# Differential attention: another order of the plain score units within each half of a turn

### What does this kernel compute?

```python
q1, q2 = (_apply_rope(q1, cos, sin), _apply_rope(q2, cos, sin))
k1, k2 = (_apply_rope(k1, cos, sin), _apply_rope(k2, cos, sin))
s1 = jnp.einsum('bhqd,bhkd->bhqk', q1, k1) * scale
s2 = jnp.einsum('bhqd,bhkd->bhqk', q2, k2) * scale
s1 = jnp.where(causal, neg, s1)
s2 = jnp.where(causal, neg, s2)
a1 = jax.nn.softmax(s1, axis=-1)
a2 = jax.nn.softmax(s2, axis=-1)
attn = a1 - lam.astype(dtype)[None, :, None, None] * a2
out = jnp.einsum('bhqk,bhkd->bhqd', attn, v)
```

### What was edited?

The score units of a half stood in one order for both halves: four units of 128, 256, 384 and 512 columns (i = 0 to 3), then two each of 320, 384, 448 and 512 (i = 4 to 7). Now each half has an order of its own. In columns, unit by unit:

| | columns |
|---|---|
| before, each half | 128 256 384 512 320 320 384 384 448 448 512 512 |
| after, units 0 to 11 | 448 448 512 512 512 256 128 320 384 384 320 384 |
| after, units 12 to 23 | 448 512 512 448 512 256 320 384 128 320 384 384 |

Every score unit stays in its half. The wait for the third count of `packT_ready` (the second half of kT) moves from unit 4 to unit 0.

```diff
-    SCORE_UNITS = ((0, 0, 4), (1, 0, 4), (2, 0, 4), (3, 0, 4)) + tuple((i, c, 2) for i in (4, 5, 6, 7) for c in (0, 2))
+    N0, N1, N2, N3 = [(i, 0, 4) for i in range(4)]
+    W = [(i, c, 2) for i in (4, 5, 6, 7) for c in (0, 2)]
+    SCORE_UNITS = ((W[4], W[5], W[6], N3, W[7], N1, N0, W[0], N2, W[2], W[1], W[3]),
+                   (W[4], W[6], N3, W[5], W[7], N1, W[0], N2, N0, W[1], W[2], W[3]))
@@ maxima
-                i, c0, n = SCORE_UNITS[k]
+                i, c0, n = SCORE_UNITS[half][k]
@@ scores
-                i, c0, n = SCORE_UNITS[k]
+                i, c0, n = SCORE_UNITS[half][k]
...
                 if u == 0:
-                    pe.wait_ge(packT_ready, B * 4 + 2)
+                    pe.wait_ge(packT_ready, B * 4 + 3)
                 if k == 0:
                     pe.wait_ge(q_block_in[half], B * 64 + 64)
-                if u == 4:
-                    pe.wait_ge(packT_ready, B * 4 + 3)
```

### Where does the old version spend its time?

One profiled execution on the slowest core, in us unless ns is written; L12 is line 12 of the kernel. 1 busy time (PEld: TensorE's weight loads), 2 busy tenths in 40 slices (PEclk: granted clock), 3 DMA queues, 4 the chain that ended last, 5 costly groups with the idle time before them and its releaser, 6 DMA issues. The chain is left out here.

```text
span 1197.7 us, 30977 instructions
## 1 busy us (share of the span) xinstructions
PE 978.2 (82%) x10976; PEld 720.7 (60%) x10976; DVE 868.1 (72%) x2352; ACT 659.0 (55%) x1247; POOL 657.6 (55%) x705
## 2 busy tenths in 40 slices
PE   2761999378898989898988895799966979999597
PEld 1440877245666666676666663688854746666376
DVE  7890877357777788888888763888858847787671
ACT  4730555344777677767776764255635634443173
POOL 4875577434444455555554424457753328898651
PEclk9885999689999999999999997899987989999899
DMA  8212432133333434444444323333332000000001
GB/s 247 81 50 92 117 107 80 49 46 55 63 55 57 61 58 70 70 69 64 67 66 60 57 40 85 117 88 105 86 95 87 1 1 1 1 2 1 1 27 45
DMA packets 273893, 75.52 MB, mean 63 GB/s; under 512 B 217040, under 2 KB 267504, under 8 KB 273360
## 3 DMA queue, kind: packets, MB, share of 16 engines
q1 hardware_dynamic: 264304, 52.51, 22.8%
q0 software_dynamic: 9440, 21.02, 5.1%
HBM read 28.08 MB, written 24.17 MB: 44 GB/s over the span
## 5 line engine op out<-in xcount | busy, mean ns | idle before, releaser
L2117 DVE TENSOR_REDUCE diff_peak<-diff_s_ps 128x2 f16<-128x384 f32 (+7 forms) x384 | 208.0, 558 | 86.6 <-PE diff_s_ps L2372 82.8
L1963 ACT ACTIVATE diff_prob<-diff_st_ps 128x512 f32<-128x512 f32 x320 | 186.7, 598 | 93.6 <-PE diff_st_ps L2394 91.5
L433 POOL DMA_INDIRECT exp_ys<-moe_y_sb,moe_dest x156 | 152.7, 979 | 86.8 <-ACT moe_y_sb L516 50.5
L2372 PE MATMUL diff_s_ps<-diff_kT,diff_q_block 128*128 128x32 f16 (+7 forms) x1024 | 129.5, 228 | 0.0
L2394 PE MATMUL diff_st_ps<-diff_qT,diff_k_pair 128*128 128x256 f16 (+3 forms) x1024 | 122.9, 233 | 0.0
L2410 PE MATMUL diff_ot_ps<-diff_prob,diff_v 128*32 128x256 f32 (+3 forms) x2048 | 109.3, 307 | 0.4 <-ACT diff_prob L1963 0.4
L509 ACT ACTIVATE moe_h_hi<-moe_h 128x512 f16<-128x512 f32 x94 | 59.2, 630 | 87.8 <-DVE moe_h L741 87.8
L2720 POOL TENSOR_TENSOR lin_y<-lin_state,lin_qT 128x512 f32<-128x512 f32 x64 | 81.1, 1267 | 15.5 <-DVE lin_state L2868 12.8
L2369 PE MATMUL diff_s_ps<-diff_mask,diff_ident_bf 128*128 128x64 bf16 (+1 forms) x384 | 79.0, 206 | 8.9 <-DVE diff_peak L2117 5.0
L2868 DVE TENSOR_TENSOR_SCAN lin_state<-lin_lam_ps,lin_kv 128x512 f32<-128x512 f32 x64 | 76.6, 1215 | 10.0 <-POOL lin_kv L2707 7.8
L503 ACT ACTIVATE moe_act<-moe_g_ps 128x512 f32<-128x512 f32 x94 | 55.7, 593 | 46.5 <-PE moe_g_ps L963 42.4
(11 more groups left out here) (403 smaller groups left out, 2909.5 us busy)
## 6 DMA issues: line engine op xcount, KB each, us to landing
moe_xg<-exp_xs SPq DMA_DIRECT2D x78, 130.0 KB, 2.2
diff_q_block<-diff_qT SPq DMA_DIRECT2D x128, 64.0 KB, 3.2
diff_k_pair<-diff_kT SPq DMA_DIRECT2D x128, 64.0 KB, 2.5
diff_v_new<-diff_v_raw SPq DMA_DIRECT2D x64, 64.0 KB
diff_yg<-exp_ys SPq DMA_DIRECT2D x14, 256.0 KB, 3.6
fetched_yg<-exp_ys SPq DMA_DIRECT2D x7, 512.0 KB, 4.2
exp_ys<-moe_y_sb,moe_dest POOLq DMA_INDIRECT x156, 2.3
all_x<-in_x SPq DMA_DIRECT2D x4, 512.0 KB, 4.9
```

What stands on the lines that cost most here:

```text
L433: nc.gpsimd.indirect_dma_start(out=ew.ys, out_offset=bass.IndirectOffsetOnAxis(ap=dest[:, s, j:j + 1], axis=0), in_=y_sb[:, s % YR, j], in ...
L1963: nc.scalar.activation(prob[:, n % RING], st_ps[:, e % 2], ACT.Exp, scale=SCALE).then_inc(exp_ready, 1)
L2117: nc.vector.tensor_reduce(peak[:, half, c0:c0 + n, i], s_ps[:, u % 2, 0:n * wd].rearrange("p (c k) -> p c k", k=wd), op=ALU.max, axis=AX.X ...
L2372: last = nc.tensor.matmul(out[:, c], q_block[:, ch, i].rearrange("p r q -> p (r q)"), kT[:, B % 2, ch, 0:wd], start=False, stop=True, skip ...
```

### How long did it take before?

| | |
|---|---|
| time, median of 3 runs | 1201.66 us (1200.69 to 1202.67) |
| profiled execution, own time | 1199.53 us |
| its span | 1197.7 us |
| TensorE matmul busy | 978.2 us, 82% |
| VectorE busy | 868.1 us, 72% |
| ScalarE busy | 659.0 us, 55% |
| GpSimd busy | 657.6 us, 55% |
| L2117, VectorE reduction of plain scores, 384 of them | 208.0 us busy, 86.6 us idle before, 82.8 of it ended by L2372 |
| L1963, ScalarE exponential, 320 of them | 186.7 us busy, 93.6 us idle before, 91.5 of it ended by L2394 |

### Faster or slower?

Slower: a run takes 0.81% more time than it did.

The changed kernel takes 1211.01 us (median of 9 runs, 1209.54 to 1213.37) against 1201.13 us for the kernel before (10 runs on the same chip): ratio 1.0081, 95% interval 1.0070 to 1.0093. It is 9.9 us slower; the prediction was 1197 us, within 1189.5 to 1203.

A forecast was written before the change was run, and what follows sets the result against it. VectorE was taken to limit the first half turn (14.49 of 15.00 us), TensorE close behind. 13 turns at 0.45 us gave 5.9 us, cut to about 0.35 us each, 4.6 us: 1197 us, range 1189.5 to 1203.

The forecast's parts named there:

- It keeps every matmul and reduction; it moves columns between units: Whole change: the same work stays, reductions priced by columns, 0.30 us for 128 and 0.62 us for 448.
- Most of the extra 0.64 us at units 0 to 3 falls into idle time: VectorE, units 0 to 3: 1,280 to 1,920 columns, mostly absorbed by idle 0.96, 0.36 and 0.66 us.
- Units 6 to 11 shrink by 0.77 us and unit 12 grows by 0.32, so the head norm's product comes 0.45 us sooner: VectorE after unit 5's reciprocal: 2,688 to 1,920 columns without gaps, unit 12 128 to 448; result at L2310 0.45 us sooner.
- TensorE goes on sooner: TensorE's waits at the value projection (0.35 us) and L2551 (0.67 us): about 0.35 us gained in 13 turns, 4.6 us.
- The later wait for kT costs nothing: Wait for kT: no cost, since TensorE waits for the same count at unit 23 of the turn before.
- The strongest way to slower: Without VectorE idle time at units 0 to 3, xT_lo and normalisation come later: 3.9 us more, 1205.5 us; slower 0.17.

### Why was the prediction wrong?

**What caused the loss.** The change puts a score unit of 448 columns at unit 0 where one of 128 stood. Its reduction takes 0.62 us instead of 0.30 on VectorE, and the normalisation of the newest block comes right behind it. At that moment GpSimd, released by TensorE's value products or by a DMA, starts two multiplications of v, 1.07 us each. Before, the normalisation had its start, usually 0.4 us or more ahead of GpSimd; after, in eight turns GpSimd was already running or began within 0.26 us. The normalisation then took 1.35 to 2.25 us instead of 0.59, and TensorE waited for it 12.5 us in all instead of 1.8. Exchanging this one unit in the old order gave 1212.3 us against 1201.5; putting the narrow unit back in the new order gave 1200.8; and leaving the new order alone but making GpSimd wait for the normalisation gave 1200.9. The cause is therefore shown from both sides. It is the collision and not the 0.3 us itself.

**"It keeps every matmul and reduction; it moves columns between units."** True for the reductions, 208.0 and 207.5 us. But the prediction priced VectorE's other work by its old durations, and these depend on what GpSimd does at the same time. This is the step that failed: what stood directly behind unit 0's reduction was left at its old price, and it cost TensorE 10.7 us more of idle time. The trace of before had the sign: two of its normalisations took 1.36 and 1.46 us, in exactly the turns where GpSimd began 0.17 and 0.31 us behind them.

**"Most of the extra 0.64 us at units 0 to 3 falls into idle time."** In its outcome it held as far as units 1 to 3 go: with only unit 0 narrow again, units 0 to 3 had 1,600 columns against 1,280, and the time was that of before. The prediction never asked what stood directly behind unit 0's reduction.

**"Units 6 to 11 shrink by 0.77 us and unit 12 grows by 0.32, so the head norm's product comes 0.45 us sooner."** The sum has the wrong last term. In every turn with four blocks in flight, and in every kernel run, the product ended 0.28 us after GpSimd's addition for the second rotation: it took 0.91 us before, and 0.58 us where only the second half's order was new and the product began 0.33 us later, and both ended at the same time after the weighting. So the 0.32 us at unit 12 cost nothing, and what counts is when GpSimd's addition ends. With GpSimd held back the product ended 8.55 us after the start of the weighting instead of 8.88 in one kind of turn, and 8.95 instead of 9.08 in the other: 0.33 and 0.13 us sooner, and not 0.45. In six turns of the latter kind VectorE met a wait that the kernel before has only in its first turn: it came to its second rotation before GpSimd had finished adding the first, whose buffer it needs. One such row of the kernel with GpSimd held back:

```profile
492.04 0.76 DVE L2159 TENSOR_TENSOR diff_by_sin<-diff_m_ps,later_rope_sin 128x256 f32<-128x256 f32 x2 [0.41 <-POOL diff_by_cos L1908]
```

**"TensorE goes on sooner", by 0.35 us in 13 turns, 4.6 us.** This is the second step that failed, and it would have left the gain out even without the collision at unit 0. What TensorE saved at some waits came back at another. Its waits in the kernel before, then in the kernel with GpSimd held back (us in total, times, longest):

```profile
PE diff_m_ps L2575 <- ACT diff_kT L2040: 10.0, 15, 1.4
PE diff_m_ps L2460 <- DVE diff_by_sin L2154: 8.7, 16, 3.1
PE diff_m_ps L2575 <- ACT diff_onT L1997: 8.6, 13, 0.7
PE diff_m_ps L2551 <- DVE diff_osq L2310: 7.3, 13, 0.7
```

```profile
PE diff_m_ps L2578 <- ACT diff_kT L2045: 12.6, 16, 1.4
PE diff_m_ps L2578 <- ACT diff_onT L2002: 8.2, 13, 0.8
PE diff_m_ps L2463 <- DVE diff_by_sin L2159: 7.9, 14, 2.9
PE diff_m_ps L2554 <- DVE diff_osq L2315: 6.0, 12, 0.6
```

At the value projection, the product and its transposes it waited 2.5 us less (24.6 against 22.1), and for ScalarE's copy of kT at the end of the turn 2.6 us more. The same shift is there with the second half's order alone (12.6 us for kT, 21.6 at the other three), and it is not there with the old order in the second half and the wide unit first (10.0 us for kT). So it comes with the second half's order and not with the narrower units 6 to 11. A turn took 28.58 us against 28.56, and the kernel with GpSimd held back 1200.9 us against 1201.5; by the interval of that ratio the gain is at most 2.5 us, and not 4.6. What sets those 28.6 us was not tested; these runs say only that moving the reductions' columns between units does not change them.

**"The later wait for kT costs nothing."** Right: the change with the 128-column unit back at unit 0, and this wait there, ran at the speed of before (1200.8 us).

**"The strongest way to slower."** It named a later VectorE, but at xT_lo of unit 3 and at the head norm, by up to 0.3 us a turn and 1205.5 us. With GpSimd held back the same columns stood ahead of xT_lo and nothing was lost. The right neighbour was three units earlier, and its price was 0.8 to 2.4 us in the turns it hit, because a slip of 0.3 us bought a stop behind one, two or, with the small product ahead of the normalisation, three GpSimd instructions.

The Trainium skill, "SBUF — State Buffer", section "Who interferes with whom", says that GpSimd uses VectorE's second pair of SBUF ports, that VectorE's `tensor_scalar` from SBUF can need both pairs and its `tensor_tensor` with two SBUF inputs shares the reading side, and that whichever starts second waits for the other's whole instruction. This trace agrees: the normalisation (a `tensor_scalar` of SBUF) and the 128x32 product (two SBUF inputs) stopped for as long as a multiplication of 1.07 us ran, and the head norm's product (two SBUF inputs) ended 0.28 us after GpSimd's addition in every turn that had one. The same section of the Trainium skill says that `tensor_reduce` does not contend; the reductions here kept 558 ns on average, before and after.

### What carries over to other kernels?

Before moving work ahead of an instruction on VectorE, lay GpSimd's timeline beside it: the margin between the two is part of the schedule, and here 0.3 us of slip cost up to 2.4 us of TensorE. A longest duration far above the median, as 1,207 against 340 ns, is the sign to look for. A collision can also be the reason why a delay costs nothing, as at the head norm's product: an instruction that ends with GpSimd's may start 0.33 us later for free. If the order must stay, one wait that puts the harmless GpSimd work behind the critical instruction removes the collision: it gave back all of the loss here. And columns moved away from a busy stretch gain only if nothing else in the turn sets its length.

### What did the runs show of the hardware?

A collision shows as busy time, not as idle time. VectorE's busy sum grew from 868.1 to 875.0 us with the same instructions, and no list of its waits names GpSimd's multiplication; only the durations and the two timelines together do.

After some of the long stops TensorE's clock was lower for a while. Stretches of the changed kernel around the collision shown above and around the last one; the column ahead of the DMA share is TensorE's granted clock:

```profile
487.00:490.00 3.00, 0.59 (x7) 0.33 (x5) 3.00 (x4) 0.95 (x3) 2.54 (x3) 1.00 0.56 58
490.00:493.00 3.00, 3.00 (x33) 2.38 (x34) 2.97 (x13) 1.96 (x4) 0.31 (x1) 0.58 0.74 98
493.00:496.00 3.00, 3.00 (x39) 1.83 (x39) 2.73 (x10) 0.61 (x2) 1.45 (x2) 0.85 0.19 26
...
668.00:671.00 3.00, 3.00 (x28) 2.55 (x27) 2.97 (x13) 1.47 (x3) 0.23 (x1) 0.50 0.83 102
```

TensorE was busy 0.59 of 3 us, and in the next 3 us it was granted 0.58 of its clock, that is mostly 1.2 instead of 2.4 GHz; after the last collision it was 0.50. In the kernel with only the wide unit moved a stop of 2.46 us was followed by a granted clock of 1.00 (546 to 549 us), so the fall does not come with every stop. In the twelve turns that lose 9.9 us the clock fell only here; in the rest of them it was 1.00. As an estimate from the two rows, 0.42 and 0.15 of 3 us each, the slower clock can account for at most 1.7 of the 9.9 us, so most of the loss is not the clock.
